# Scan stage: three of sixteen products with C on GpSimd, summed one unit later, with four buffers of products

## What was changed

Of the 16 units of a sequence, units 3, 10 and 13 get their product with C on GpSimd. For these ScalarE first copies C from PSUM to one of two new SBUF tiles `Cs`, between its copy of B and its decay, and this copy is what frees the PSUM buffer of C. GpSimd makes the product after its own input of three units later. TensorE sums these products one step later than those of the other units. The products lie in four buffers where there were three. The scan gets a wait for the GpSimd product of four units before, since it writes over those states.

```diff
--- before.py
+++ after.py
@@ -420,8 +420,9 @@
             Bs = [isb(f"Bs{i}", [P, NS, SEQ]) for i in range(RING)]
             dBu = [isb(f"dBu{i}", [P, NS, SEQ]) for i in range(RING)]
             hs = [isb(f"hs{i}", [P, NS, SEQ]) for i in range(4)]
-            hc = [isb(f"hc{i}", [P, NS, SEQ]) for i in range(RING)]
+            hc = [isb(f"hc{i}", [P, NS, SEQ]) for i in range(4)]
             du = [isb(f"du{g}", [P, SEQ]) for g in range(G)]
+            Cs = [isb(f"Cs{i}", [P, NS * SEQ]) for i in range(2)]
             yT = isb("yT", [P, G, SEQ])
             ps_B = [ips(f"ps_B{i}") for i in range(2)]
             ps_C = [ips(f"ps_C{i}") for i in range(2)]
@@ -431,12 +432,24 @@
             bc_made, t1_ready, rest_ready, t2_ready, t3_ready = (sem(s) for s in ("bc_made", "t1", "rest", "t2", "t3"))
             stack_in, zeros = [sem(f"stack_in{i}") for i in range(2)], sem("zeros")
             b_made, b_kept, c_made, du_ready, dBu_done = (sem(s) for s in ("b_made", "b_kept", "c_made", "du_ready", "dBu_done"))
-            dA_ready, scan_done, hc_done, summed = sem("dA_ready"), sem("scan_done"), sem("hc_done"), sem("summed")
+            dA_ready, scan_done, summed = sem("dA_ready"), sem("scan_done"), sem("summed")
+            hc_done, hp_done, c_kept = sem("hc_done"), sem("hp_done"), sem("c_kept")
             gated, out_made, x_added = sem("gated"), sem("out_made"), sem("x_added")
             ROWS_IN = 16 * 4 * TERMS

             ORDER = ((0, 0), (1, 0), (0, 1), (1, 1))
             SP_AT = ((1, 3), (2, 4))
+
+            ON_POOL = (3, 10, 13)
+
+            def on_pool(k):
+                return k % PER in ON_POOL
+
+            def by_pool(k):
+                return sum(on_pool(i) for i in range(k + 1))
+
+            def by_vector(k):
+                return k + 1 - by_pool(k)

             def piece(hf):
                 return slice(hf * PIECE, hf * PIECE + PIECE)
@@ -480,7 +493,10 @@
                         repeat(ps_B[k % 2], 0, k).then_inc(b_made, 1)

                     def repeat_c(k):
-                        need(pe, hc_done, k - 1)
+                        if k >= 2 and on_pool(k - 2):
+                            pe.wait_ge(c_kept, by_pool(k - 2))
+                        elif k >= 2:
+                            pe.wait_ge(hc_done, by_vector(k - 2))
                         repeat(ps_C[k % 2], 2, k).then_inc(c_made, 1)

                     def sums(k):
@@ -489,9 +505,12 @@
                             need(pe, gated, G * b + g)
                             nc.tensor.matmul(ps_y[:, 0:SEQ], skip[:, g, :], UC[:, g, b * SEQ:b * SEQ + SEQ],
                                              start=True, stop=False, skip_group_check=True)
-                        pe.wait_ge(hc_done, k + 1)
+                        if on_pool(k):
+                            pe.wait_ge(hp_done, by_pool(k))
+                        else:
+                            pe.wait_ge(hc_done, by_vector(k))
                         for j in range(NS):
-                            ins = nc.tensor.matmul(ps_y[:, 0:SEQ], ident[:, :], hc[k % RING][:, j, :],
+                            ins = nc.tensor.matmul(ps_y[:, 0:SEQ], ident[:, :], hc[k % 4][:, j, :],
                                                    start=False, stop=(c == CH - 1 and j == NS - 1), skip_group_check=True)
                         ins.then_inc(summed, 1)

@@ -514,8 +533,10 @@
                             repeat_b(k + 2)
                         if k < UNITS:
                             repeat_c(k)
-                        if 2 <= k < UNITS + 2:
+                        if 2 <= k < UNITS + 2 and not on_pool(k - 2):
                             sums(k - 2)
+                        if 3 <= k < UNITS + 3 and on_pool(k - 3):
+                            sums(k - 3)
                         if at == 4 and b >= 1:
                             out_proj(b - 1)
                         if at == 1 and b + 1 < SEQS:
@@ -533,6 +554,11 @@
                         act.wait_ge(b_made, k + 1)
                         need(act, dBu_done, k + 1 - RING)
                         nc.scalar.copy(Bs[k % RING][:, :, :].rearrange("p j l -> p (j l)"), ps_B[k % 2][:, :]).then_inc(b_kept, 1)
+
+                    def keep_c(k):
+                        act.wait_ge(c_made, k + 1)
+                        need(act, hp_done, by_pool(k) - 2)
+                        nc.scalar.copy(Cs[by_pool(k) % 2][:, :], ps_C[k % 2][:, :]).then_inc(c_kept, 1)

                     def decay(k):
                         b, g, c = k // PER, k // CH % G, k % CH
@@ -559,6 +585,8 @@
                     for k in range(UNITS):
                         if k + 2 < UNITS:
                             keep_b(k + 2)
+                        if k and on_pool(k - 1):
+                            keep_c(k - 1)
                         if k + 1 < UNITS:
                             decay(k + 1)
                         if k % PER == 1 and k // PER + 1 < SEQS:
@@ -574,6 +602,8 @@
                     def scan(k):
                         dve.wait_ge(dA_ready, k + 1)
                         dve.wait_ge(dBu_done, k + 1)
+                        if k >= 4 and on_pool(k - 4):
+                            dve.wait_ge(hp_done, by_pool(k - 4))
                         nc.vector.tensor_tensor_scan(hs[k % 4][:, :, :].rearrange("p j l -> p (j l)"), ps_dA[k % 2][:, :],
                                                      dBu[k % RING][:, :, :].rearrange("p j l -> p (j l)"), 0.0,
                                                      ALU.mult, ALU.add).then_inc(scan_done, 1)
@@ -581,7 +611,7 @@
                     def weight(k):
                         dve.wait_ge(c_made, k + 1)
                         dve.wait_ge(scan_done, k + 1)
-                        nc.vector.tensor_tensor(hc[k % RING][:, :, :].rearrange("p j l -> p (j l)"), ps_C[k % 2][:, :],
+                        nc.vector.tensor_tensor(hc[k % 4][:, :, :].rearrange("p j l -> p (j l)"), ps_C[k % 2][:, :],
                                                 hs[k % 4][:, :, :].rearrange("p j l -> p (j l)"), ALU.mult).then_inc(hc_done, 1)

                     def gate(b, g):
@@ -612,7 +642,7 @@
                                 gate(n // G, n % G)
                         if k < UNITS:
                             scan(k)
-                        if 1 <= k <= UNITS:
+                        if 1 <= k <= UNITS and not on_pool(k - 1):
                             weight(k - 1)
                         if at == 5 and 1 <= b <= SEQS:
                             add_out(b - 1)
@@ -642,10 +672,21 @@
                         nc.gpsimd.tensor_tensor(dBu[k % RING][:, :, :], Bs[k % RING][:, :, :],
                                                 du[g][:, :].unsqueeze(1).to_broadcast([P, NS, SEQ]), ALU.mult).then_inc(dBu_done, 1)

+                    def weight(k):
+                        pool.wait_ge(c_kept, by_pool(k))
+                        pool.wait_ge(scan_done, k + 1)
+                        nc.gpsimd.tensor_tensor(hc[k % 4][:, :, :].rearrange("p j l -> p (j l)"), Cs[by_pool(k) % 2][:, :],
+                                                hs[k % 4][:, :, :].rearrange("p j l -> p (j l)"), ALU.mult).then_inc(hp_done, 1)
+
                     low_parts(0)
                     step_input(0, 0)
-                    for k in range(UNITS):
-                        inputs(k)
+                    for k in range(UNITS + 3):
+                        if k < UNITS:
+                            inputs(k)
+                        if k >= 3 and on_pool(k - 3):
+                            weight(k - 3)
+                        if k >= UNITS:
+                            continue
                         b, at = divmod(k, PER)
                         if at == 4:
                             step_input(b, 1)
```

## What the kernel has to compute

```python
H, N, K, R = 8, 16, 4, 8
...
delta = jax.nn.softplus(jnp.einsum('hblr,hdr->hbld', dt, dt_proj_w) + dt_proj_b[:, None, None, :])
A = -jnp.exp(A_log)
...
def step(h, inp):
    d, b, c, uu = inp
    dA = jnp.exp(d[..., None] * A[:, None, :, :])
    h = dA * h + (d * uu)[..., None] * b[:, :, None, :]
    y = jnp.sum(h * c[:, :, None, :], axis=-1)
    return (h, y)
h0 = jnp.zeros((H, B, Di, N), x.dtype)
_, ys = jax.lax.scan(step, h0, (d_t, b_t, c_t, u_t))
y = jnp.moveaxis(ys, 0, 2) + uc * D[:, None, None, :]
y = y * jax.nn.silu(z)
```

## Baseline

| what | before |
|---|---|
| median of three runs | 4567.06 us |
| the profiled execution's own time / its span | 4563.17 us / 4561.4 us |
| busy over the whole span: TensorE, VectorE, ScalarE, GpSimd | 91%, 81%, 73%, 57% |
| scan stage: start of the first and of the last scan | 111.3 us, 579.4 us |
| longest, shortest and median scan (128x512) | 1225, 1208, 1214 ns |
| longest, shortest and median product with C on VectorE | 681, 662, 666 ns |

### One profiled run, no edit

How to read it: one execution, slowest core, us unless ns; L and a number is a source line. 1 busy time by engine, 2 the same in 40 slices (tenths; PEclk the granted TensorE clock), 3 DMA queues, 4 the chain that set the end, 5 groups by cost and what they waited for, 6 DMA issues and landing times. The chain is left out here.

```text
span 4561.4 us, 146871 instructions
## 1 busy us (share of the span) xinstructions
PE 4151.4 (91%) x58830; PEld 3056.0 (67%) x58830; DVE 3686.5 (81%) x7146; ACT 3310.8 (73%) x6164; POOL 2579.3 (57%) x3075
## 2 busy tenths in 40 slices
PE   6888877899499998999999999999989999999996
PEld 4666655677267776777767777777767777677775
DVE  4999966566488887888878888888878888888884
ACT  5777722455378887888878887788878888788885
POOL 1777733111266665666656666666656666566662
PEclk8999978899799999999999999999999999999997
DMA  1000010433111111211111111111111111111111
GB/s 28 15 15 15 11 23 6 58 56 55 51 51 35 42 34 48 52 34 35 42 48 44 43 35 45 45 43 42 34 47 48 38 35 43 47 35 43 33 39 53
DMA packets 188693, 176.18 MB, mean 39 GB/s; under 512 B 130927, under 2 KB 171128, under 8 KB 177144
## 3 DMA queue, kind: packets, MB, share of 16 engines
q1 hardware_dynamic: 184952, 166.45, 15.6%
q10 hardware_dynamic: 3072, 0.40, 0.1%
HBM read 23.82 MB, written 4.20 MB: 6 GB/s over the span
## 5 line engine op out<-in xcount | busy, mean ns | idle before, releaser
L2297 POOL TENSOR_TENSOR l_qk<-l_qk,l_t 128x512 f32<-128x512 f32 x768 | 973.3, 1273 | 563.2 <-DVE l_t L2114 562.8
L1756 PE MATMUL l_ps_w<-l_Wqkv,l_sT 128*128 128x512 f32 x2304 | 1157.3, 611 | 24.2 <-DVE l_t L2114 11.9
L2326 POOL TENSOR_TENSOR l_qk<-l_qk,l_rn 128x512 f32<-128x512 f32 x768 | 798.6, 1050 | 21.4
L1942 ACT ACTIVATE l_sq<-l_ps_w 128x512 f32<-128x512 f32 x768 | 460.6, 600 | 225.1 <-PE l_ps_w L1756 219.4
L1756 PEld LDWEIGHTS l_ps_w<-l_Wqkv,l_sT 128*128 128x128 f32 x2304 | 394.4, 191 | 254.3 <-issue 188.6
L2099 DVE TENSOR_REDUCE l_n<-l_sq 128x8 f32<-128x512 f32 x768 | 509.4, 674 | 66.7 <-ACT l_sq L1942 50.5
L1766 PE MATMUL l_ps_t<-ident,l_qk 128*128 128x128 f32 x3072 | 471.3, 276 | 10.7 <-POOL l_qk L2326 4.1
L1766 PEld LDWEIGHTS l_ps_t<-ident,l_qk 128*128 128x128 f32 x3072 | 354.8, 141 | 99.8 <-issue 78.1
L1818 PE MATMUL l_ps_o<-l_PTz,l_Vs 128*64 128x64 f32 x6144 | 404.7, 229 | 9.2 <-issue 7.9
L1818 PEld LDWEIGHTS l_ps_o<-l_PTz,l_Vs 128*64 128x64 f32 x6144 | 315.0, 138 | 128.3 <-ACT l_PTz L1983 80.9
L1818 PE MATMUL l_ps_o<-l_PTz,l_V 128*64 128x64 f32 x6144 | 386.9, 223 | 12.1 <-issue 12.1
(11 more groups left out here) (279 smaller groups left out, 9552.2 us busy)
## 6 DMA issues: line engine op xcount, KB each, us to landing
l_Vs<-l_V SPq DMA_DIRECT2D x96, 768.0 KB, 5.4
l_Vs<-l_V SPq DMA_DIRECT2D x96, 128.0 KB, 5.3
l_Wqkv<-in_w_qkv_dram SPq DMA_DIRECT2D x12, 768.0 KB, 4.8
m_stack<-m_T SPq DMA_DIRECT2D x192, 32.0 KB, 1.9
a_qs<-a_qs SPq DMA_DIRECT2D x96, 64.0 KB
a_ks<-a_ks SPq DMA_DIRECT2D x32, 192.0 KB
l_xs<-X SPq DMA_DIRECT2D x96, 64.0 KB
l_xf<-X SPq DMA_DIRECT2D x96, 64.0 KB
```

What stands on the lines that cost most here:

```text
L1756: nc.tensor.matmul(ps_w[j % 2][:, :], sT[:, t * P:t * P + P], Wqkv[:, c * CH:c * CH + CH], start=True, stop=True).then_inc(qkv_made, 1)
L1942: nc.scalar.activation(sq[c % 2][:, :], ps_w[j % 2][:, :], ACT.Square).then_inc(sq_done, 1)
L2297: nc.gpsimd.tensor_tensor(qk[:, 4 * t + c, :], qk[:, 4 * t + c, :], t2[c % 2][:, :], ALU.add).then_inc(roped, 1)
L2326: nc.gpsimd.tensor_tensor(v, v, rn[:, t, HC * c:HC * c + HC].unsqueeze(2).to_broadcast([P, HC, D]), ALU.mult).then_inc(scaled, 1)
```

## Forecast, written ahead of the run

VectorE was taken to bound the scan stage. Moving three products saves 1.8 us a sequence, 28 us at most; 0.6 us a sequence returns as waits for GpSimd, leaving 19 us: 4548 us, range 4536 to 4561 us.

## Timing with the edit

Run time went up by 0.89%.

The changed kernel takes 4609.4 us (median of three runs, 4602.51 to 4611.81) against 4567.06 us, a ratio of 1.0089 with a 95% interval of 1.0069 to 1.0109: 42 us slower, where 19 us faster was predicted.

A forecast was written before the change was run, and what follows sets the result against it.

The forecast's parts named there:

- VectorE bounds the stage, and a product costs it 0.59 us: Scan stage: VectorE, busy 98.98 of 100 us, is the limit; three products fewer a sequence give at most 28 us.
- GpSimd needs 1271 ns for a product: Scan stage: each moved product takes GpSimd as long as its input multiply, adding 3.8 us a sequence, to 27.3 us.
- ScalarE has room for the copy: Scan stage: three copies of C at 587 ns add 1.8 us to ScalarE's 22.1 us a sequence, which it can take.
- TensorE does the same work: Scan stage: TensorE's work is unchanged by the move; no time was added or taken for it.
- GpSimd gives 0.6 us a sequence back and 1.2 us stay: Scan stage: scans waiting for GpSimd return some 0.6 of each sequence's 1.8 us, leaving 1.2 us, 19 us in all.
- The strongest way to the other side: Scan stage: added products delay GpSimd's next inputs by 1.27 us, VectorE waits; 33 us slower, about 4600 us; chance of slower 0.07.

## Looking back

### Why the prediction was wrong

**VectorE bounds the stage, and a product costs it 0.59 us: right.** VectorE was busy 98.98 us in 100. In the changed kernel a product still takes 0.58 us of VectorE, and where nothing was late two scans follow each other at 1.13 us. Three products less in each of 16 sequences free 28 us.

**GpSimd needs 1271 ns for a product: right.** It took 1268 ns, and GpSimd came to 26.65 us of work a sequence, where 27.3 were forecast. VectorE's instructions did not become longer beside it. The Trainium skill, SBUF — State Buffer, "Who interferes with whom", says that a VectorE instruction with at most one SBUF input, outside its two-port modes, does not contend with GpSimd. Scan and product here read one operand from PSUM, and the trace agrees with 1215 ns beside 1214 and 665 beside 666.

**ScalarE has room for the copy: this is the step that failed.** The prediction weighed its busy time (22.1 us of 29.3), saw that the copy stands ahead of a decay and that two scans now follow each other, and gave this no price. The main cause of the loss is that the scans of units 12 and 15, which now follow on a scan with no product between, waited for ScalarE's decay: 2.55 us a sequence, where three products free 1.74. ScalarE takes its instructions in the order of its program, and its decay stood behind a copy of B that had to wait for TensorE: at the scan of unit 15 it could have begun at 326.06 us and began at 328.33. Before, the decay was done 0.10 us ahead of the scan of unit 12 and 0.41 us ahead of that of unit 15. The change takes away the 0.58 us product that lay between and puts a copy of C ahead, which adds 0.48 us to the path (from the start of the copy to that of the decay in the trace). At unit 12 this makes the decay 0.96 us late, and the two scans there started 2.12 us apart, 0.99 more than the 1.13. At unit 15 the late sum on TensorE, 0.86 us ahead of B, comes on top: that makes 1.51 us, and the scans started 2.69 us apart, 1.56 more. Over the stage VectorE's waits for decays rose from 6.0 to 55.9 us. It was shown: with the decay alone moved ahead of the two copies in these steps, the waits fell to 11.6 us and the kernel took 4562.55 us, 0.9994 of the kernel before, where it had taken 1.0089. With only the copy of C behind the decay it took 1.0029.

**TensorE does the same work: right, but not at the same clock.** Its waits for VectorE's late products left it idle for 2 us at a time, and in twelve of 15 sequences its granted clock then fell to 0.50. From the scan at 133.12 to the scan at 614.83 us, the scans of unit 12 of the first and of the last sequence, lie 15 sequences. These are 481.7 us. At the 31.06 us of a sequence at full clock they would be 465.9, and at the 29.42 us of a sequence of the kernel before 441.3. So of some 40 us about 16 are the clock that followed on the late decays, and about 25 are what VectorE lost at full clock, less what was freed: half of it is the two scans above, the other half delays of 0.1 to 0.3 us at four more places, for decays, for the sums on TensorE and, 0.23 us at the scan of unit 8, for GpSimd. Moving only the late sum ahead of C, which shortens TensorE's wait there from 1.93 to 1.40 us, left no half-clock stretch and brought the kernel to 1.0030; that edit also brought B earlier.

**GpSimd gives 0.6 us a sequence back and 1.2 us stay: wrong too, in size.** In the changed kernel scans waited only 1.4 us in all for GpSimd, since the decays had slowed VectorE first. With the decay moved ahead of the two copies, 7.5 us of waits for GpSimd and 11.6 for decays were left, and a sequence was 0.16 us shorter than before, not 1.2. Read from the distances of starts in one sequence, GpSimd gave back about 0.8 us there, near the 0.6 forecast, and ScalarE as much again, which had no place in the sum; in part because the copies now hold the decay of the next unit. With unit 3 alone moved a sequence was 0.22 us shorter, not 0.59: GpSimd's inputs run into the split of the next sequence, as the prediction feared, which took 0.23 us, and a late decay took 0.13.

**The strongest way to the other side** was named as GpSimd delaying its own next inputs, with 4600 us. The sign and nearly the size came, but by another engine: scans waited 1.4 us for GpSimd over the stage and 55.9 for decays, so that the likeness to 4600 us is chance.

### What to carry to other kernels

An engine's idle share does not say that it has room at the place where work is added: look at what the instruction behind the insertion feeds, and by how many hundred ns it comes early (here 0.10 and 0.41 us, so it has to be read at the very unit). Taking work off the full engine also takes away the time that covered the others' latency, so add the removed time and the inserted time and compare them with that spare time. Where an in-order engine must wait for a slow producer, put what does not depend on that producer ahead of it.

### What the runs showed of the hardware

A wait on VectorE cost twice here: after TensorE had stood idle for 1.9 and 2.0 us for it in one sequence, its granted clock fell to 0.50, and that sequence took 32.74 us instead of 31.06. It is not certain to fall: in three of 15 sequences the clock stayed at 1.00, in one of them with waits of 1.94 and 2.00 us at the same places, and what decides is open. With only the late sum moved ahead of C the scans still waited 37.2 us for decays over the stage, but the granted clock stayed at 1.00 between 120 and 580 us.
